# Moving the split weights by 64 bytes in every SBUF partition

**Trace summary.** One profiled execution on the slowest core, in us unless ns is written; L12 is line 12 of the kernel. 1 busy time (PEld: TensorE's weight loads), 2 busy tenths in 40 slices (PEclk: granted clock), 3 DMA queues, 4 the chain that ended last, 5 costly groups with the idle time before them and its releaser, 6 DMA issues.

```text
span 199.0 us, 3339 instructions
## 1 busy us (share of the span) xinstructions
PE 194.6 (98%) x1194; PEld 161.0 (81%) x1194; DVE 133.8 (67%) x297; ACT 92.6 (47%) x194; POOL 1.7 (1%) x11
## 2 busy tenths in 40 slices
PE   8999999999999999999999999999999999999993
PEld 7846846546556759999999999999999999999993
DVE  0577352346548687696878867887877878878743
ACT  2315546306306675494545534535436345364440
POOL 3000000000000000000000000000000000000000
PEclk9999999999999999999999999999999999999998
DMA  6999999999999999601888692069189860000003
GB/s 230 380 415 409 403 406 407 408 407 410 404 409 415 407 414 416 263 0 7 27 237 134 173 185 12 3 246 112 8 282 77 27 27 0 0 3 0 0 3 92
DMA packets 11312, 41.09 MB, mean 206 GB/s; under 512 B 1376, under 2 KB 2592, under 8 KB 11296
## 3 DMA queue, kind: packets, MB, share of 16 engines
q1 hardware_dynamic: 11168, 40.76, 66.1%
q10 hardware_dynamic: 128, 0.11, 0.2%
HBM read 39.03 MB, written 0.46 MB: 198 GB/s over the span
## 4 chain that ended last, share of the span: by engine, by line
PE 86%; DMA 8%; SPq 3%; DVE 1%; issue 0%; POOL 0%; POOLq 0%
PE scores L946 30%; PE ptb L984 18%; PE ob L946 8%; DMA rows<-ctx_n 8%; PE scores L1082 8%; PE ob L1059 6%; SPq L298 2%; PE tail L854 2%; PE ptb L846 2%; PE mb L864 1%; PE mb L1045 1%; PE ob L911 1%; PE ptb L875 1%; DVE rows L839 1%; PE mb L911 1%; PE ob L901 1%
## 5 line engine op out<-in xcount | busy, mean ns | idle before, releaser
L490 ACT CAST hhi<-rows 128x448 fp32r<-128x448 f32 (+1 forms) x33 | 18.3, 555 | 49.9 <-DVE rows L771 48.0
L776 DVE TENSOR_TENSOR hlo<-rows,hhi 128x448 fp32r<-128x448 f32 (+1 forms) x33 | 20.1, 611 | 16.5 <-ACT hhi L490 16.2
L946 PE MATMUL scores<-x2hi,whi 128*128 128x448 f32 (+1 forms) x114 | 29.6, 341 | 0.0
L946 PE MATMUL scores<-x2hi,wlo 128*128 128x448 f32 (+1 forms) x114 | 29.3, 338 | 0.0
L946 PE MATMUL scores<-x2lo,whi 128*128 128x448 f32 (+1 forms) x114 | 29.2, 337 | 0.0
L662 DVE TENSOR_TENSOR wlo<-ring,whi 128x768 fp32r<-128x768 f32 x28 | 26.8, 958 | 2.2
L403 ACT CAST whi<-ring 128x768 fp32r<-128x768 f32 x28 | 23.2, 830 | 0.0
L1059 PE MATMUL ob<-rows,probsT 125*56 125x256 f32 x192 | 22.0, 381 | 0.2 <-DMA rows<-ctx_n 0.2
L984 PE MATMUL ptb<-hhi,whi 128*128 128x448 f32 x60 | 21.8, 363 | 0.0
L984 PE MATMUL ptb<-hhi,wlo 128*128 128x448 f32 x60 | 21.7, 362 | 0.0
L984 PE MATMUL ptb<-hlo,whi 128*128 128x448 f32 x60 | 21.6, 360 | 0.0
(11 more groups left out here) (207 smaller groups left out, 256.6 us busy)
## 6 DMA issues: line engine op xcount, KB each, us to landing
rows<-ctx_n SPq DMA_DIRECT2D x24, 512.0 KB, 12.7
ring<-ctx_t SPq DMA_DIRECT2D x24, 500.0 KB, 8.2
ring<-wffn SPq DMA_DIRECT2D x14, 768.0 KB, 12.5
rows<-w32T SPq DMA_DIRECT2D x6, 224.0 KB, 11.2
front<-xw SPq DMA_DIRECT2D x1, 768.0 KB, 4.4
first<-wffn SPq DMA_DIRECT2D x1, 768.0 KB, 15.6
first<-wffn SPq DMA_DIRECT2D x2, 384.0 KB, 15.7
wkv<-wproj SPq DMA_DIRECT2D x1, 512.0 KB, 10.3
```

Source lines behind the costliest of these rows:

```text
L490: act.copy(hhi[u % 2][:, t], hid[u % 2][:, t]).then_inc(hhi_done, 1)
L776: dve.tensor_tensor(hlo[u % 2][:, t], hid[u % 2][:, t], hhi[u % 2][:, t].bitcast(F32), ALU.subtract).then_inc(hlo_done, 1)
L946: ins = mm(dst, w[k], xx[:, k, t], start=n == 0, stop=n == 3 * KD - 1)
```

**Timings so far.**

- time before, median of 3 runs: 200.88 us (200.41 to 200.92)
- the profiled execution: 200.79 us, span 199.0 us
- TensorE busy: 194.6 us, 98% of the span
- TensorE weight loads busy: 161.0 us, 81%
- VectorE busy: 133.8 us, 67%
- ScalarE busy: 92.6 us, 47%
- HBM read: 39.03 MB
- mean granted clock of TensorE: 0.997

**Task.**

```python
x = x + xattn(layernorm(x), ctx, ctx, wq, wk, wv, wo)   # keys: ctx and the 56 new rows
h = layernorm(x); probs = softmax(h @ router_w.T)
w = top_p_weights(probs, 0.9)
for e in range(8):                                       # gate, up: 512 x 256; down: 256 x 512
    out = out + (silu(h @ gate_w[e].T) * (h @ up_w[e].T)) @ down_w[e].T * w[:, e:e + 1]
x = x + out
```

**Change tried.** A new tensor `lead` of 16 floats (64 bytes) is put ahead of `whi`, and the tensor `gap` behind `probsT` shrinks from 48 to 32 floats. Neither is read or written. So all from `whi` to `probsT` (`whi`, `first`, `wlo`, `front`, `xn`, `xnT`, `qT`, `kT`, `vn`, `wo`, `wkv`, `rws`, `probs`, `probsT`) lies 64 bytes later. `ring` and `rows` in front, and all behind `gap` (`on`, `oT_hi`, `oT_lo`, `x2hi`, `x2lo`, `hhi`, `hlo` and what follows), stay. No instruction, wait or transfer is added or taken away.

```diff
         ring = [sb(f"ring{i}", [P, WCOLS]) for i in range(TSLOTS)]
         rows = [sb(f"rows{i}", [P, CH * D]) for i in range(NSLOTS)]
+        lead = sb("lead", [P, 16])
         whi = [sb(f"whi{i}", [P, WCOLS], F32R) for i in range(2)]
...
         probsT = sb("probsT", [P, (CH + 1) * PT])
-        gap = sb("gap", [P, 48])
+        gap = sb("gap", [P, 32])
         on = sb("on", [P, D])
```

**Forecast.** The prediction took context transfers to bound the kernel up to about 72 us and TensorE from about 84 to 192 us. Its sum was 200.9 + 0 us, so 200.9 us, 8 times in 10 between 199.8 and 202.4 us.

**Effect.** Slower: a run takes 1.4% more time than it did.

The changed kernel takes 204.07 us (median of 5 runs, 202.25 to 204.26) against 200.90 us (200.41 to 201.04) for the kernel before: 1.0144 times as long over all runs, 95% interval 1.0099 to 1.0189 (the medians alone stand 1.6% apart). It is slower by about 3 us. The profiled execution took 204.08 us, with a span of 202.3 us against 199.0 us.

A forecast was written before the change was run, and what follows sets the result against it.

The forecast's parts named there:

- Where the change can act: Engine accesses to shifted tensors and transfers landing in them; up to about 72 us transfers set the end, counted 0 us.
- Which engine sets the end: From about 84 to 192 us TensorE sets the end; it doesn't wait for VectorE and ScalarE at the splits.
- The step that failed: Matmuls from about 84 to 192 us: one pace at many addresses, so 0 ns on each of some 520.
- The rival that came true: Weight load meets moving operand at worse distance: 200 to 205 ns, 2.6 us, end 203.5 us; slower by over 0.3%: 0.28.
- A reading that doesn't hold: In TensorE's matmuls, loads' 188 ns leave about 12 ns of each 200 in which no weight is read.
- a faster end: If part of the 12 ns came from addresses, some of 6.2 us over 520 matmuls returns; faster by over 0.3%: 0.14.

**Why the prediction was wrong.**

**What was measured, and its main cause.** The change costs 3.2 us (204.07 against 200.90 us). The cause is the distance between the start of the weights being loaded and the start of the moving operand, modulo 256 bytes of the partition. It was 64, and the change made it 0. TensorE's matmuls of 448 columns, each with a weight load of its own, then follow at 206.7 ns instead of 200 ns. By 498 matmuls that is 3.3 us, the whole difference of the spans. With the weights left where the change put them and the moving operands moved along by 64 bytes, the kernel took 200.64 us. With the weights where they were and only the moving operands 64 bytes nearer it took 203.98 us. So it is the distance that decides between these two times, and neither operand's own place.

**Where the change can act.** The prediction counted 0 us for the transfers and the attention up to about 84 us. This holds: the same matmuls start at 77.42 us after and 77.44 us before.

**Which engine sets the end.** That TensorE alone sets the end of the experts' stage, and that VectorE and ScalarE don't hold it up there, holds too. That they aren't the hidden partner of the slow pace is also seen in the changed kernel's profile. Its last split of VectorE starts at 189.4 us and takes 0.96 us; behind it nobody but TensorE touches the shifted split weights, and the last 24 matmuls still take 4.96 us where they took 4.81.

**The step that failed: "operands at many different addresses already give one pace, so a shift of the weights by 64 bytes leaves it".** The many addresses were all one distance. The operands differ by the sizes of the tensors: a weight tile by 512 bytes, a split buffer by 12288, the second half of `x2hi` and `hhi1` by 1792, `x2lo` by 3584. Each of these is a multiple of 256 (1792 = 7 x 256, 3584 = 14 x 256, 12288 = 48 x 256). So the even pace of 200 ns over the whole stage was one sample and not many, and it said nothing about another distance. Shifts of 256 bytes indeed do nothing (200.82 us with the moving operands 256 bytes later). The other steps of 64 do: 202.75 us at distance 128, 201.94 us at distance 192. Of the four distances the kernel before had the best.

**The rival that came true.** The prediction's way to a slower end was that the weight load meets the streaming operand at a worse distance, with the pace going from 200 to 205 ns and the end to 203.5 us. That is what happened, only with 206.7 ns and on 498 matmuls. It was held for the less likely. That its price came close is luck: no row stood behind the 205 ns, and the three other distances turned out to cost 2.3, 4.0 and 6.7 ns a matmul (2.6 in the faster of the two rhythms at distance 0).

**A reading that doesn't hold.** The prediction took the weight load's record of 187 to 188 ns for the time in which weights are read, and so counted 12 ns of each 200 in which none are. The same profile speaks against it. Where the matmuls have 224 columns, their loads are recorded with 192 ns and yet start 112 ns apart, so these records overlap one another and can't be read as the time that a load needs. From the kernel before, 77.5 to 80.5 us (count, then ns least/median/most):

```profile
L946 PEld LDWEIGHTS scores<-x2hi,wlo x10: 191/192/192, 77.4 to 80.2; 128*128 128x128 f32 x10
```

So the 6.2 us that the prediction put at most on a faster end had no ground in that record, and that the record stays at 187 to 188 ns after the change says nothing against a slower load. None of the four distances gave a pace under 200 ns.

**Why the time of the changed kernel jumps.** At distance 0 there are two rhythms, one of 206.7 ns and one of 202.6 ns. TensorE takes one up at the start of an unbroken row of matmuls and keeps it. In the changed kernel's profile the slower followed the router's transposes. With short extra matmuls put into it that break the row six times, the faster followed the transposes and each break. The run of 202.25 us among those at 204 us fits a row at 202.6 ns: 498 x 4.1 ns = 2.0 us less. There is no trace of that run, but a kernel with the same distance was profiled at 202.18 us and shows this rhythm.

**Loading weights beside a running matmul.** The Trainium skill, page "TensorE: Matmul & The Clock Gate", section "Step-by-step: what each phase is for", says: "Loading the next tile's weights doesn't steal SBUF read bandwidth from the running matmul." By it one would expect the distance of the two operands not to matter, and the change to cost nothing. The runs here disagree: with no instruction changed, the spacing is 200 ns at one distance and 206.7 ns at another. The measurement decides.

The same page of the Trainium skill, section "Back-to-back issue gap", gives N / 2.4 + 2.5 ns for an isolated matmul of N columns on the full clock, and says that for a stream of load and matmul pairs this is too much at many columns. For 448 columns it makes 189.2 ns, an estimate from that page. The stream of pairs in this case doesn't come below it: its spacing of 200 to 206.7 ns lies 11 to 18 ns above.

**What stays open.** Which part of the memory or of TensorE makes the distance count, and why modulo 256, no run shows. Distances 64 and 0 were measured with the weights at two places each; 128 and 192 at one place each, so that there the operands' own places aren't told apart from the distance. Distances that aren't steps of 64 bytes weren't tried, nor other element types. What picks between the two rhythms at distance 0 is known only as far as that it happens at the start of a row. The kernel with both operands 64 bytes later was 0.1% faster; its profile puts that ahead of the experts' stage (which begins 0.5 us sooner and takes the same 99.64 us), but why wasn't followed up.

**What to carry to other kernels.**

Where TensorE loads weights for every long matmul, the place of the weights against the moving operand is worth a run of its own: here the distances 64, 128, 192 and 0 gave 200.9, 202.75, 201.94 and 204.07 us with the same instructions. Hold that distance (modulo 256 bytes) fixed when tensors are added or resized between the two, or a harmless new buffer shows up as a loss of 1.6% (3.2 of 200.9 us). And before an even pace is read as "addresses don't matter", work out whether the addresses in it differ in anything but multiples of one size.

**What was not expected of the hardware.**

- TensorE's spacing of matmuls is a rhythm of three or five steps that repeats for a hundred microseconds, once a row is under way to within 1 ns or so: 202, 200, 198 ns at distance 64; 207, 207, 206 or 199, 207, 202, 203, 202 at 0; 211, 200, 210, 195, 204 at 128; 207, 199, 201 at 192.
- The same program with the same addresses has two paces, 202.6 and 206.7 ns, in different runs and even in one run (1.22 us for six ahead of the transposes at 91 us and 1.24 behind them in one profile, 1.24 and 1.22 in another). This moves its time by 2 us at an unchanged granted clock of 1.00.
- Matmuls of 224 columns, with a weight load each, didn't mind the distance: 30 of them take 3.34 us before and after the change. For half of the tokens their moving operand starts 896 bytes further on, so the distance of these was 192 before and 128 after, and they start 112 ns apart in both.
- At 224 columns the records of the weight loads last 192 ns and start 112 ns apart. So there the recorded length of a load is not the time that it takes up.
